# Splitting the 2048-point Hadamard transform of a weight into two TensorE passes

## The diff under test

The 16-point part leaves the chunks. What TensorE has transformed over 128 points is stored at once, in a scratch laid out so that a row of 128 partitions holds 8 whole groups of 16. When a feed-forward group's 256 rows come back, they are split into two halves of a pair (`f2z_hi`, `f2z_lo`), multiplied on TensorE with a 128 x 128 matrix of 16-point Hadamard blocks (`had2_r`), and split again from PSUM. For groups 1 to 7 this pass stands in the last batch of the group before, after its first gate and up products; for group 0 it stands where chunk 7 was, before the last o projection. The chunks move: none in batch 0 (chunk 0 is loaded, transposed and split at its end), three each in batches 1 and 2, two in batch 3. Their loads read runs of 512 elements of W2 rather than of 32; the transpose picks its elements with a stride. `gb_bc` moves to another place in SBUF and is loaded after the last bias addition.

```diff
...
-    w2t_dram = nc.dram_tensor("w2_hadamard_scratch", [NBLK, P, D], F32, kind="Internal").ap()
+    w2t_dram = nc.dram_tensor("w2_hadamard_scratch", [P, NBLK, D], F32, kind="Internal").ap()
...
-        c_raw = put("c_raw", [P, NBLK, DC], F32, r_c)
+        c_raw = put("c_raw", [P, DC // Q32, D], F32, r_c)
         c_tr = put("c_tr", [P, NBLK, DC], F32, r_c + CB)
         c_hi = put("c_hi", [P, NBLK, DC], F32R, r_c + 2 * CB)
         c_lo = put("c_lo", [P, NBLK, DC], F32R, r_c + 3 * CB)
-        c_pp = put("c_pp", [P, NBLK, DC], F32, r_c + 3 * CB)
...
+        f2z_lo = put("f2z_lo", [P, GB, D], F32R, r_c + 2 * CB)
+        f2z_hi = put("f2z_hi", [P, GB, D], F32R, r_c + 3 * CB)
...
+        def chunk_at(b, j):
+
+            n = 3 * (b - 1) + j
+            return n if 0 <= n < NCH else None
...
                 if t == 0 and b >= 1:
-                    for i in range(2):
-                        use(tr_at, ("chunk", 2 * b - 1, i))
+                    use_chunk(chunk_at(b, 0))
...
+                if t == 1 and b >= 1:
+                    use_chunk(chunk_at(b, 1))
...
-            for i in range(2):
-                use(tr_at, ("chunk", 2 * b, i))
+            if b >= 1:
+                use_chunk(chunk_at(b, 2))
...
-        def butterfly(eng, n, s, u):
-
-
-
-            if s == 0:
-                eng.wait_ge(chunk_evac, 2 * n + 2)
-            else:
-                eng.wait_ge(chunk_step, 8 * n + 2 * s)
-            src, dst = (c_tr, c_pp) if s % 2 == 0 else (c_pp, c_tr)
-            a = src[:, :, :].rearrange("p (n u h) d -> p n u (h d)", u=2, h=1 << s)
-            o = dst[:, :, :].rearrange("p (n u h) d -> p n u (h d)", u=2, h=1 << s)
-            eng.tensor_tensor(o[:, :, u, :], a[:, :, 0, :], a[:, :, 1, :], (ALU.add, ALU.subtract)[u]).then_inc(chunk_step, 1)
...
                 for q in range(NQ):
-                    for v in range(DC // Q32):
-                        r0 = n * DC + v * Q32
-                        src = W2[r0:r0 + Q32, :].rearrange("j (k a i) -> j k a i", a=NQ, i=Q32)[:, :, q, :]
-                        dst = c_raw[Q32 * q:Q32 * q + Q32, :, v * Q32:(v + 1) * Q32]
-                        sp.dma_start(dst, src).then_inc(ld_chunk, 16)
+                    src = W2[n * DC:(n + 1) * DC, q * D:(q + 1) * D].rearrange("(v j) i -> j v i", j=Q32)
+                    sp.dma_start(c_raw[Q32 * q:Q32 * q + Q32, :, :], src).then_inc(ld_chunk, 16)
...
             def store_chunk(n):
-                sp.wait_ge(chunk_step, 8 * (n + 1))
-                sp.dma_start(w2t_dram[:, :, n * DC:(n + 1) * DC].rearrange("b p d -> p b d"), c_tr[:, :, :]).then_inc(st_chunk, 16)
+                sp.wait_ge(chunk_evac, 2 * (n + 1))
+                sp.dma_start(w2t_dram[:, :, n * DC:(n + 1) * DC], c_tr[:, :, :]).then_inc(st_chunk, 16)
...
             def load_f2(g):
-                sp.dma_start(f2raw[:, :, :], w2t_dram[bass.ds(g * GB, GB), :, :].rearrange("b p d -> p b d")).then_inc(ld_f2, 16)
+                rows = w2t_dram.rearrange("p b d -> (p b) d")[bass.ds(g * GB * P, GB * P), :]
+                sp.dma_start(f2raw[:, :, :], rows.rearrange("(i q) d -> q i d", q=P)).then_inc(ld_f2, 16)
...
             load_weight(QW)
             sp.wait_ge(tr_full, tr_at[("h", 0, KT - 1)] + 1)
             load_xa(1)
+            sp.wait_ge(wmx_used, 1)
+            sp.dma_start(wmx[:, :, :], wmod_of(5)).then_inc(ld_wmx, 16)
+            sp.wait_ge(w_tr, 2 * KT)
+            load_weight(OW)
             sp.wait_ge(spread_ready, 1)
             load_chunk(0)
-            sp.wait_ge(wmx_used, 1)
-            sp.dma_start(wmx[:, :, :], wmod_of(5)).then_inc(ld_wmx, 16)
-            load_chunk(1)
-            sp.wait_ge(w_tr, 2 * KT)
-            load_weight(OW)
             sp.wait_ge(wmx_used, 2)
             sp.dma_start(wmx[:, :, :], wmod_of(3)).then_inc(ld_wmx, 16)
             sp.wait_ge(w_tr, 3 * KT)
             sp.dma_start(wmx2[:, :, :], wmod_of(4)).then_inc(ld_wmx2, 16)
             sp.wait_ge(g_step, 10)
...
-            sp.wait_ge(att_full, NB * KT)
+            sp.wait_ge(xob_ready, NB * TT)
             sp.dma_start(gb_bc[:, :, :], g_dram[:, 1, :].partition_broadcast(P)).then_inc(ld_gb, 16)
-            store_chunk(NCH - 1)
-            sp.wait_ge(st_chunk, 16 * NCH)
-            load_f2(0)
             sp.wait_ge(pj_full, len(pj_at))
...
+            def hadamard2(g, banks, full):
+
+                pe.wait_ge(z_lo, g + 1)
+                for i in range(GB):
+                    nc.tensor.matmul(banks[i][:, :], had2_r[:, :], f2z_hi[:, i, :], start=True, stop=False)
+                    nc.tensor.matmul(banks[i][:, :], had2_r[:, :], f2z_lo[:, i, :], start=False, stop=True).then_inc(full, 1)
...
                     if t == 0 and b >= 1:
-                        hadamard(2 * b - 1)
+                        hadamard(chunk_at(b, 0))
...
                 for t in range(TT):
                     project_tile("v", b, t)
+                    if t == 1 and b >= 1:
+                        hadamard(chunk_at(b, 1))
...
-                hadamard(2 * b)
+                if b >= 1 and chunk_at(b, 2) is not None:
+                    hadamard(chunk_at(b, 2))
...
-            hadamard(NCH - 1)
+            for i in range(2):
+                wait_tr(("f2", 0, i))
+            pe.wait_ge(had2_ready, 1)
+            hadamard2(0, f2_first, tr_full)
...
+                    if b == NB - 1 and i == 0 and more:
+                        if first:
+                            pe.wait_ge(val_act, act_at[("h2", NB - 1, KT - 1)] + 1)
+                        else:
+                            pe.wait_ge(f2_ready, g + 1)
+                        hadamard2(g + 1, tr, f2_ps)
...
+            def weight2_raw_hi(g):
+                act.wait_ge(ld_f2, 16 * g + 16)
+                nc.scalar.activation(f2z_hi[:, :, :], f2raw[:, :, :], ACT.Copy).then_inc(z_hi, 1)
+
+            def weight2_to_hi(banks):
+                for i in range(GB):
+                    mm = nc.scalar.activation(f2_hi[:, i, :], banks[i][:, :], ACT.Copy)
+                mm.then_inc(f2_hi_done, 1)
...
+            weight2_raw_hi(0)
             inverse_hi(NB - 1)
...
-            chunk_out(NCH - 1)
+            act.wait_ge(tr_full, tr_at[("f2", 0, 1)] + 1)
+            weight2_to_hi(f2_first)
...
-                        weight2_to_hi(g)
+                        act.wait_ge(f2_ps, 2 * g)
+                        weight2_to_hi(tr)
...
+                    if b == NB - 2 and i == 0 and more:
+                        if first:
+                            act.wait_ge(tr_full, tr_at[("f2", 0, 1)] + 1)
+                        else:
+                            act.wait_ge(f2_ps, 2 * g)
+                        weight2_raw_hi(g + 1)
...
             def chunk_transpose(n):
-                dve.wait_ge(ld_chunk, 16 * NQ * (DC // Q32) * (n + 1))
+                dve.wait_ge(ld_chunk, 16 * NQ * (n + 1))
                 if n >= 1:
                     dve.wait_ge(st_chunk, 16 * n)
-                nc.vector.transpose(c_tr[:, :, :], c_raw[:, :, :]).then_inc(chunk_tr, 1)
+                nc.vector.transpose(c_tr[:, :, :].rearrange("p r (v j) -> p r v j", j=Q32),
+                                    c_raw[:, :, :].rearrange("p v (i r) -> p r v i", r=NBLK)).then_inc(chunk_tr, 1)
...
+            def weight2_raw_lo(g):
+                dve.wait_ge(z_hi, g + 1)
+                nc.vector.tensor_tensor(f2z_lo[:, :, :], f2raw[:, :, :], f2z_hi[:, :, :].bitcast(F32), ALU.subtract).then_inc(z_lo, 1)
+
+            def weight2_to_lo(g, banks):
+                dve.wait_ge(f2_hi_done, g + 1)
+                for i in range(GB):
+                    op = nc.vector.tensor_tensor(f2_lo[:, i, :], banks[i][:, :], f2_hi[:, i, :].bitcast(F32), ALU.subtract)
+                op.then_inc(f2_ready, 1)
...
+                if s == 3:
+                    dve.wait_ge(had_step, 8)
+                    nc.vector.tensor_copy(had2_r[:, :], dst[:, :]).then_inc(had2_ready, 1)
...
-                    if b >= 1 and t >= 1:
-                        butterfly(dve, 2 * b - 1, t - 1, 0)
+                    if b >= 1 and t == 2:
+                        chunk_transpose(chunk_at(b, 1))
...
+                if b >= 1:
+                    chunk_to_lo(chunk_at(b, 1))
...
-                        chunk_transpose(2 * b)
+                    if t == 2 and b >= 1 and chunk_at(b, 2) is not None:
+                        chunk_transpose(chunk_at(b, 2))
...
+                        if b >= 1 and chunk_at(b, 2) is not None:
+                            chunk_to_lo(chunk_at(b, 2))
...
-                    if t == 2:
-                        for u in range(2):
-                            butterfly(dve, 2 * b, 0, u)
...
-                for u in range(2):
-                    butterfly(dve, 2 * b, 1, u)
...
-                    if t == 0:
-                        for s in (2, 3):
-                            for u in range(2):
-                                butterfly(dve, 2 * b, s, u)
...
```

(127 more changed lines are left out.)

## The computation

```python
# x: (4, 512, 512) f32; W1, W3: (2048, 512); W2: (512, 2048); c: (4, 512); wmod: (512, 3072)
mod = (silu(c) @ wmod).reshape(4, 6, 1, 512)
sa, ca, ga, sb, cb, gb = (mod[:, i] for i in range(6))
ga, gb = (sign(g) * maximum(abs(g), 0.25) for g in (ga, gb))
h = layernorm(x) * (1 + ca) + sa
x = x + ga * linear_attention(h)        # 16 heads of 32, elu + 1 features, o projection, biases
h = layernorm(x) * (1 + cb) + sb
hidden = silu(h @ W1.T) * (h @ W3.T)    # 2048 wide
hidden = fwht(hidden)                   # Walsh-Hadamard over the 2048, scaled by 2048 ** -0.5
x = x + gb * (hidden @ W2.T)
```

## Where the time went without the edit

| | |
|---|---|
| time, median of 3 runs | 867.33 us (866.96 to 868.37) |
| the profiled execution's own time, and its span | 867.85 us, 866.1 us |
| PE busy | 806.7 us (93%) |
| DVE busy | 474.6 us (55%) |
| ACT busy | 276.2 us (32%) |
| POOL busy | 404.4 us (47%) |
| chain that ended last, by engine | PE 76%, DVE 15%, issue 3%, ACT 3%, POOL 2%, DMA 1% |
| chain that ended last, butterfly (DVE L359) | `c_tr` 3%, `c_pp` 3% |
| 66 to 100 us: PE, DVE busy; granted clock | 17.38 us, 28.24 us; 0.77 |
| 265 to 297 us: PE, DVE busy; granted clock | 26.09 us, 29.55 us; 0.89 |
| 297 to 327 us: PE, DVE busy; granted clock | 22.03 us, 28.43 us; 0.94 |
| 386 to 858 us (feed-forward): PE busy; granted clock | 472.00 us; 1.00 |

### Profiler output for the unedited kernel

How to read it: one execution, slowest core, us unless ns; L and a number is a source line. 1 busy time by engine, 2 the same in 40 slices (tenths; PEclk the granted TensorE clock), 3 DMA queues, 4 the chain that set the end, 5 groups by cost and what they waited for, 6 DMA issues and landing times.

```text
span 866.1 us, 10691 instructions
## 1 busy us (share of the span) xinstructions
PE 806.7 (93%) x3577; PEld 643.3 (74%) x3577; DVE 474.6 (55%) x686; ACT 276.2 (32%) x437; POOL 404.4 (47%) x301
## 2 busy tenths in 40 slices
PE   6896599899899689999999999999999999999997
PEld 3673378578577467878888888888888888888885
DVE  4789559789689896644434434434434333433333
ACT  3656356357256224342112212212212212212111
POOL 4337253884884683672532542442442342353232
PEclk9899699999899899999999999999999999999999
DMA  8873531532456326511200300200300300000112
GB/s 235 168 152 77 137 97 25 127 93 37 110 130 161 94 78 173 119 26 33 42 0 26 48 2 21 48 3 1 66 7 0 63 9 0 24 0 0 49 51 96
DMA packets 166140, 56.87 MB, mean 66 GB/s; under 512 B 146764, under 2 KB 148816, under 8 KB 166104
## 3 DMA queue, kind: packets, MB, share of 16 engines
q1 hardware_dynamic: 166104, 56.42, 26.7%
HBM read 43.79 MB, written 12.60 MB: 65 GB/s over the span
## 4 chain that ended last, share of the span: by engine, by line
PE 76%; DVE 15%; issue 3%; ACT 3%; POOL 2%; DMA 1%; SPq 0%; POOLq 0%; DVEq 0%; ACTq 0%
PE bank L544 24%; PE bank L546 24%; PE bank L545 24%; DVE c_tr L359 3%; DVE c_pp L359 3%; DVE val L1114 2%; PE bank L645 1%; DVE xa L1050 1%; DMA xa<-_attn_hidden_states_dram 1%; DVE ot L1175 1%; PE bank L582 1%; POOL h_lo L1442 1%; DVE xt L368 1%; DVE stats L1037 1%; DMA w_hadamard_scratch<-c_tr 0%
## 5 line engine op out<-in xcount | busy, mean ns | idle before, releaser
L375 POOL TENSOR_TENSOR x1res<-x1res,ot 128x512 f32<-128x512 f32 x126 | 163.2, 1295 | 197.6 <-DVE ot L1353 187.4
L544 PE MATMUL bank<-h_hi,f_hi 128*128 128x512 f32 x512 | 202.2, 395 | 6.9 <-DVE ot L1175 3.2
L546 PE MATMUL bank<-h_hi,f_lo 128*128 128x512 f32 x512 | 201.4, 393 | 0.0
L545 PE MATMUL bank<-h_lo,f_hi 128*128 128x512 f32 x512 | 201.2, 393 | 0.0
L1353 DVE TENSOR_TENSOR ot<-bank,gb_bc 128x512 f32<-128x512 f32 x128 | 87.9, 691 | 97.3 <-POOL x1res L375 59.5
L1367 DVE TENSOR_TENSOR hid<-bank,gate 128x512 f32<-128x512 f32 x64 | 44.2, 691 | 167.6 <-PE bank L546 166.7
L544 PEld LDWEIGHTS bank<-h_hi,f_hi 128*128 128x128 f32 x512 | 96.5, 188 | 30.3 <-DVE ot L1175 3.7
L546 PEld LDWEIGHTS bank<-h_hi,f_lo 128*128 128x128 f32 x512 | 96.4, 188 | 21.8
L545 PEld LDWEIGHTS bank<-h_lo,f_hi 128*128 128x128 f32 x512 | 96.5, 189 | 21.6
L999 ACT ACTIVATE gate<-bank 128x512 f32<-128x512 f32 x64 | 38.3, 598 | 231.0 <-PE bank L546 231.0
L544 PE MATMUL bank<-f_hi,hd_hi 128*128 128x512 f32 x256 | 100.0, 391 | 0.0
(11 more groups left out here) (163 smaller groups left out, 1248.9 us busy)
## 6 DMA issues: line engine op xcount, KB each, us to landing
fraw<-in_L_ffn_W_dram SPq DMA_DIRECT2D x256, 32.0 KB, 1.9
wmx<-in_L_wmod_dram SPq DMA_DIRECT2D x4, 1024.0 KB, 5.1
c_raw<-in_L_ffn_W_dram SPq DMA_DIRECT2D x64, 64.0 KB, 2.6
w_hadamard_scratch<-c_tr SPq DMA_DIRECT2D x8, 512.0 KB, 4.0
xt<-_attn_hidden_states_dram SPq DMA_DIRECT2D x16, 256.0 KB, 3.3
x_scratch<-xt SPq DMA_DIRECT2D x16, 256.0 KB, 3.1
x1res<-x_scratch SPq DMA_DIRECT2D x4, 1024.0 KB, 6.7
f2raw<-w_hadamard_scratch SPq DMA_DIRECT2D x8, 512.0 KB, 3.6
```

Of the source, the lines that this page charges most:

```text
L375: eng.tensor_tensor(xr, xr, ot[:, t % 2, :], ALU.add).then_inc(added, 1)
L544: nc.tensor.matmul(o, l_hi, r_hi, start=first, stop=False)
L545: nc.tensor.matmul(o, l_hi, r_lo, start=False, stop=False)
L546: return nc.tensor.matmul(o, l_lo, r_hi, start=False, stop=last)
```

## Measured

The edit hardly moved the run time (+0.44%).

The kernel became slower: 870.37 us, median of 13 runs (868.84 to 874.66), against 867.36 us for the kernel before (865.27 to 868.37). The ratio is 1.0044, 95% interval 1.0028 to 1.006. The profiled execution took 871.75 us, with a span of 870.0 us.

What follows compares the result with a forecast made beforehand. It took TensorE as the bound in feed-forward and VectorE's butterflies as what makes TensorE wait in attention. 11 + 13 + 2 - 10.9 - 1.6 = 13.5 us gained, from 867.3 to about 853.5 us, range 846 to 861 us.

Steps and rivals of the forecast that it cites:

- All of it goes: At batch 0's end, the claim that TensorE's whole 13.4 us wait for a chunk's low part disappears; 11 us counted.
- the danger in the feed-forward part: Load, split, pass and PSUM split late, or hidden tiles delayed: 3 us in each of seven groups, about 874 us.
- 11 us at batch 0's end: Gain from the 13.4 us wait there, less than all because the gate's short operations and weight loads stay.
- 13 us at the o tiles: Gain in attention from 16.3 us of TensorE waits for evacuated o projection tiles, with butterfly steps right before each.
- 2 us for the rest: Gain from smaller butterfly delays beside k and v tiles, and the faster clock where TensorE no longer pauses.
- the price of the second pass: Cost in the feed-forward part, where TensorE is full: seven groups' 28 added matmuls at 0.39 us, 10.9 us.

## Review

### Why the prediction was wrong

I predicted 853.5 us, 846 to 861 us, with 0.90 for faster; the kernel took 870.4 us against 867.4 us before, slower by 0.44% (0.28% to 0.6%).

**The main cause: two transfers in the wrong place of the DMA queue's order.** The weight is transformed in chunks of 64 columns, and the change loads chunk 1 and stores chunk 0 in the queue's turn for batch 1. Ahead of them, in program order, the queue waits 15.6 us for the modulation columns, and then issues two gate loads and four input loads. The four loads of chunk 1 follow from 102.8 us on and have landed at about 110.9 us. Chunk 0's data are ready at 93.9 us; their store is issued at 104.9 us and has landed by 112.4 us. VectorE is about to transpose chunk 1 into the buffer that this store reads, and stands 12.84 us for the two, though the work behind that transpose is urgent: the bias of a k tile and the modulation columns. TensorE stands 13.1 us for them, where it stood 1.7 us before. With that store and that load issued ahead of the queue's wait, and nothing else changed, the kernel took 857.7 us, 12.7 us less than the change (ratios to the kernel before 0.9898 and 1.0044), and TensorE's wait was 1.7 us again. What each of the two transfers is worth alone was not run. By the landing times the store alone, issued early, would have freed the transpose only some 1.5 us sooner (an estimate, 112.4 - 110.9). The time of that run lies inside the range that I gave, but the range was for a kernel with neither this wait nor the other delays named below.

**The step that failed** is "All of it goes". It stood behind this reading: at batch 0's end VectorE does 10.3 us of butterflies and then idles 4.57 us for a store before it can transpose chunk 1. From it I took 11 us of TensorE's 13.4 us wait there as gained and kept, and I put no other delay from the transfers into the sum. The gain arose at first: the 13.43 us wait became 4.17 us, which is 9.3 us, and the first matmul of the chunk moved from 96.5 to 87.9 us. But the wait for the store did not go. In both kernels chunk 1's transpose waits for chunk 0's store. The change moved that transpose in between batch 1's k tiles, and moved the store and chunk 1's load behind the queue's wait, so 4.57 us of VectorE's idle time became 12.84 us. The first attention product, 28 us after that matmul, started at 115.85 us, against 113.79 us before: the whole gain was lost, and 2 us more. I had looked for the danger in the feed-forward part, where the new chain might come late. There it caused no wait of TensorE: the waits listed after 330 us add up to 3.3 us (1.9 us before), and none of them is for these splits. I had not followed what each wait of the DMA queue now stood in front of.

**Right: the butterflies bounded attention.** I took 26 us for their removal: 11 us at batch 0's end, 13 us at the o tiles, 2 us for the rest. The kernel before with the butterflies simply left out took 838.3 us, 27.5 us less. That the sum came so close is in part luck, since its terms were off both ways: the wait at batch 0's end fell by 6.5 us (13.4 to 6.9), the waits for o tiles by all of their 16.3 us, and about 4.7 us are left for the rest. In the change itself the first fell by 9.3 us and the second by 14.5 us, to 1.8 us.

**Mis-sized: the price of the second pass.** For its 28 matmuls in groups 1 to 7 I took 28 x 0.39 = 10.9 us, from the durations of matmuls that stand back to back. The profile shows them overlapping: they start 0.23 us apart, and 28 x 0.23 = 6.4 us. With the pass left out in groups 1 to 7 the kernel took 863.55 us, 6.3 us less than the change. This made the forecast about 4.5 us too slow, so it hid part of the other error. The page "TensorE: Matmul & The Clock Gate" of the Trainium skill, section "Step-by-step: what each phase is for", puts the gap between back-to-back matmuls of 512 columns at about 216 ns and counts the drain apart; the rows here, 2095 matmuls in 480 us or 229 ns each, are 6% above it, and what was measured decides. A duration longer than the spacing, 0.39 us, agrees with a drain that is counted apart.

**What is left.** 838.3 us, and 6.3 us for the pass in seven groups, and 1.7 us for group 0's four matmuls (0.43 us apart there, at the lower clock) would be 846 us. The change took 24 us more. The two transfers explain 12.7 us of them. What makes up the other 11 us is not shown by a run; there is only a reading of the traces. Between 60 and 330 us, and without the wait for the modulation columns, TensorE's waits add up to 25.1 us in the change and to 15.9 us in the kernel without butterflies, 9.2 us more. In batches 2 and 3 the second chunk's transpose again idles 4.07 and 4.17 us for the first chunk's store, and TensorE then waits 1.1 and 1.2 us for a k tile's bias and 2.8 us, twice, for the chunk's low part. A wait of 2.8 us before the last batch's second attention product was 0.6 us in the kernel before, and one of 2.8 us at the start of the feed-forward part was 1.7 us. The transpose itself, which reads with a stride now and takes 1.94 us instead of 1.24 us, isn't it: with a contiguous transpose the kernel took 870.2 us (ratio 1.0032, 1.001 to 1.0054), the same within the intervals.

### What to carry to other kernels

Where one queue issues all transfers in program order, moving a piece of work to another stage means reading that order again: for each store that frees a buffer and each load that fills one, ask which waits stand ahead of it and which engine needs the buffer next, and how urgent that engine's following work is. A saving on the critical path is kept only as far as the next such wait, so follow it past the stage in which it arises. The price of added matmuls on a full TensorE is their spacing in the timeline (0.23 us here) and not their duration (0.39 us). A busy stretch divided by its count of matmuls gives it, and it could be read ahead of the change: the kernel before has 2060 matmuls in the 472 us from 386 to 858 us. Where a profile names one transfer as the end of a wait, look up when the other transfers that the instruction needs have landed; one may be almost as late.

### What was not expected of the hardware

- A VectorE transpose of 128x1024 f32 took 1.94 us when it read single f32 elements with a stride of 16 elements (64 bytes), and 1.24 us when contiguous. The "SBUF — State Buffer" page of the Trainium skill, section "Door 1: The DMA port swizzle (why `[64,N]` ≈ `[32,N]`)", tells of 16-byte lines and a penalty for an access that crosses to a new one; the rows agree with a penalty, but only these two patterns were run, so no run here shows that 16 bytes are where it begins.
- The same 512 KB store took 4.1 us to land as a median of eight, and 7.5 us when it was issued right behind ten loads. With it and the load issued earlier it took 4.1 us again. No run separates the ten loads from other traffic.
- The 13.1 us wait cost more than itself: the matmul after it lasted 0.76 us, against 0.47 us for the same one with the two transfers issued early, and the mean granted clock of the 36 us around it was 0.81; without the wait it was 1.00. The eight matmuls right behind it took 3.5 us instead of 1.9 us.
